# Dummy products of TensorE in small groups behind events, and ScalarE's next table loaded inside the norm, in a four-layer network on eight cores

**Trace summary.** The page is one execution under the profiler, slowest core; times in us unless marked ns, Lnnn a source line. Parts: engine busy times, 40 slices in busy tenths (PEclk is TensorE's granted clock), DMA queues, the critical chain, the costliest instruction groups (busy, mean ns, idle before and its releaser), DMA issues. The chain is left out here.

```text
span 400.2 us, 7405 instructions; the slowest of 8 cores (393.6 to 400.2 us)
## 1 busy us (share of the span) xinstructions
PE 297.7 (74%) x2957; PEld 202.4 (51%) x2957; DVE 193.9 (48%) x583; ACT 162.7 (41%) x297; POOL 19.1 (5%) x35
## 2 busy tenths in 40 slices
PE   0349967875868786998878785777859799766793
PEld 0137753543626454896644373443326577553561
DVE  1436984324244535212363535734664696854333
ACT  3245433444524236653324553332335673333124
POOL 2000210000000003000000000000002000400100
PEclk9988986799998999999699999997868899987558
DMA  8999990000000000000000000000000000000000
GB/s 197 307 344 323 340 324 8 2 2 0 2 0 2 0 2 2 0 2 0 0 2 2 0 2 1 2 2 0 1 0 3 2 2 2 3 4 1 2 0 13
DMA packets 2162, 19.00 MB, mean 47 GB/s; under 512 B 208, under 2 KB 848, under 8 KB 1232
## 3 DMA queue, kind: packets, MB, share of 16 engines
q1 hardware_dynamic: 2128, 18.53, 14.5%
HBM read 18.40 MB, written 0.13 MB: 46 GB/s over the span
## 5 line engine op out<-in xcount | busy, mean ns | idle before, releaser
L262 PE MATMUL PS<-masks 128*128 128x512 bf16 x137 | 42.6, 440 | 11.0 <-PEq L102 8.9
L131 ACT ACT_TABLE_LOAD x29 | 37.2, 1283 | 20.1 <-PEq L102 19.4
L1047 ACT ACTIVATE big<-PS 128x1536 f32<-128x1536 f32 (+1 forms) x20 | 26.4, 1323 | 39.2 <-PE PS L972 39.2
L410 PE MATMUL PS<-w_l_mixer,R 128*128 128x128 f32 x26 | 8.0, 375 | 30.0 <-DVE R L379 18.9
L947 PE MATMUL PS<-masks 128*128 128x256 bf16 (+1 forms) x128 | 21.2, 289 | 11.4 <-DVE qk L1061 6.2
L262 PEld LDWEIGHTS PS<-masks 128*128 128x128 bf16 x137 | 14.0, 110 | 28.3 <-issue 18.9
L1057 DVE TENSOR_REDUCE turned<-PS 128x4 f32<-128x512 f32 (+2 forms) x24 | 20.3, 888 | 12.2 <-PE PS L956 12.2
L410 PEld LDWEIGHTS PS<-w_l_mixer,R 128*128 128x128 f32 x26 | 3.9, 156 | 36.8 <-issue 19.1
L947 PEld LDWEIGHTS PS<-masks 128*128 128x128 bf16 x128 | 10.5, 99 | 19.6 <-DVE qk L1061 9.0
L1037 DVE COPY tmps<-PS 128x256 f32<-128x256 f32 x14 | 6.0, 425 | 29.2 <-PE PS L982 29.2
L1233 ACT ACTIVATE big<-PS,w_l_attend 128x256 f32<-128x256 f32 x32 | 13.6, 477 | 10.5 <-PE PS L1201 10.5
(11 more groups left out here) (340 smaller groups left out, 587.7 us busy)
## 6 DMA issues: line engine op xcount, KB each, us to landing
w_l_up<-in_l_up SPq DMA_DIRECT2D x2, 2048.0 KB, 32.8
w_l_down<-in_l_down SPq DMA_DIRECT2D x2, 2048.0 KB, 39.3
w_l_experts<-in_l_experts SPq DMA_DIRECT2D x1, 3038.0 KB, 14.9
w_l<-in_l SPq DMA_DIRECT2D x1, 2993.5 KB, 52.6
w_l_attend<-in_l_attend SPq DMA_DIRECT2D x1, 1724.0 KB, 21.9
w_l_mixer<-in_l_mixer SPq DMA_DIRECT2D x1, 864.0 KB, 46.3
w_l_mixer<-in_l_mixer SPq DMA_DIRECT2D x1, 529.0 KB, 17.4
w_l_mixer<-in_l_mixer SPq DMA_DIRECT2D x1, 323.5 KB, 5.7
```

Of the source, the lines that this page charges most:

```text
L131: act.activation(net.scratch[:, net.tables:net.tables + 1], net.w["eps"][:, 0:1], func)
L262: pe.matmul(self.PS[:, bank, :], self.ident_bf[:], self.masks[:, 0:512].bitcast(BF16), start=True, stop=True)
L410: ins = pe.transpose(PS[:, 0, t * P:(t + 1) * P], (net.R if tok is None else tok)[:, t, :], w["ident"][:])
L1047: act.activation(ex[g % 2][:, :, 0:cols], PS[:, base:base + 4, 0:cols], ACT.Exp, scale=scale).then_inc(exp_ready, 1)
```

**Timings so far.**

| | before |
|---|---|
| median of 3 runs | 401.94 us (401.73 to 403.37) |
| profiled execution, its own time | 401.99 us |
| its span (slowest core, core 1) | 400.2 us |
| spans of the eight cores | 393.6 to 400.2 us |
| TensorE products busy | 297.7 us (74%) |
| VectorE / ScalarE busy | 193.9 us (48%) / 162.7 us (41%) |
| dummy products (L262) | 137, busy 42.6 us |
| table loads (L131) | 29, 1283 ns each |

**Reference program.**

```python
x = x + _layernorm(_L0_attn_ref(_layernorm(x), ...))   # decay scan, then a small MLP
x = x + _layernorm(_L0_ffn_ref(_layernorm(x), ...))    # 8 experts and a shared one, top 2
x = x + _layernorm(_L1_attn_ref(_layernorm(x), ...))   # two attentions, rope, one local
x = x + _layernorm(_L1_ffn_ref(_layernorm(x), ...))    # twice: attention, 8 gelu experts, top 2
x = x + _layernorm(_L2_attn_ref(_layernorm(x), ...))   # local attention, pair mixing
x = x + _layernorm(_L2_ffn_ref(_layernorm(x), ...))    # 8 linear experts, top 2
x = x + _layernorm(_L3_attn_ref(_layernorm(x), ...))   # gated slot attention, as a scan
x = x + _layernorm(_L3_ffn_ref(_layernorm(x), ...))    # sigmoid routing, 8 bf16 experts, a shared one
```

**Change tried.** In a norm the single group of dummies becomes groups behind the events of each of its steps; new groups stand in the rope projections, routing, pair mixing, the linear experts, the last mixer and ahead of the last experts. In the first section float32 products stand in for the masks. A norm can be given the next stage's table and loads it right behind its last square root; that stage then has no load of its own. `attend` loads the square root's table at its end.

```diff
-WARM_NORM, WARM_ADDED, WARM_OF_NORMED = 5, 4, 2
+WARM_STATS, WARM_VAR, WARM_SD, WARM_ADDED = 3, 2, 2, 6
+WARM_CHOOSE, WARM_PAIRS, WARM_SUMS, WARM_LEVEL = 6, 8, 3, 1
-WARM_PROJECT, WARM_ATTEND, WARM_OUT, WARM_MEAN, WARM_GATE = 4, 2, 1, 3, 8
+WARM_PROJECT, WARM_ATTEND, WARM_OUT, WARM_MEAN, WARM_GATE = 3, 2, 1, 3, 8
...
 keep_warm:
-        if "masks" in self.warm:
-            for i in range(count):
+        for i in range(count):
+            if "masks" in self.warm:
                 pe.matmul(self.PS[:, bank, :], self.ident_bf[:], self.masks[:, 0:512].bitcast(BF16), start=True, stop=True)
+            elif i % 2 == 0:
+                pe.matmul(self.PS[:, bank, 0:2 * P], self.w["ident"][:], self.w["L0a_fc"][:], start=True, stop=True)
...
 norms, ScalarE, behind the square roots:
+            if table is not None:
+                load_table(net, act, table)
             if T is not None:
...
 norms, TensorE:
-                net.keep_warm(pe, sum(WARM_OF_NORMED if of_normed(s) else WARM_ADDED if steps[s][-1] is not None else WARM_NORM
-                                       for s in range(len(steps))))
+                net.keep_warm(pe, WARM_STATS)
+                for s in range(len(steps)):
+                    pe.wait_ge(var_ready, s + 1)
+                    net.keep_warm(pe, WARM_VAR)
+                    pe.wait_ge(sd_ready, s + 1)
+                    net.keep_warm(pe, WARM_ADDED if steps[s][-1] is not None else WARM_SD)
...
 route: (the load_table at the start of ScalarE's part is gone; so in l0mlp, l0_experts,
 project_turned, gelu_experts, l2_experts and l3_mixer, whose norms now have table=...)
             gate_logits(net, pe, 0, gate_w, mean, logits_ready)
+            net.keep_warm(pe, WARM_VAR)
...
 project_rope:
             net.keep_warm(pe, WARM_PROJECT)
+            pe.wait_ge(squared, 1)
+            net.keep_warm(pe, WARM_PROJECT)
+            pe.wait_ge(summed, 1)
+            net.keep_warm(pe, WARM_PROJECT)
+            pe.wait_ge(sd_ready, 1)
+            net.keep_warm(pe, WARM_VAR)
...
 attend, ScalarE's end:
+            load_table(net, act, ACT.Sqrt)
...
 pair mixing of l2_mixer:
+            net.keep_warm(pe, WARM_PAIRS)
...
 l2_experts:
+            pe.wait_ge(exp_ready, 1)
+            net.keep_warm(pe, WARM_CHOOSE, bank=5)
             pe.wait_ge(weights_ready, 1)
...
             weighted_biases(net, pe, E, 7, w["L2f_b"][:], bias_ready)
+            for i in range(4, E * NT, 4):
+                pe.wait_ge(summed, i)
+                net.keep_warm(pe, WARM_SUMS, bank=5)
...
 l3_mixer:
-            pairs(range(4, LAST), 4).then_inc(high_ready, 1)
+            pairs(range(4, LAST), 4)
+            for i in range(3):
+                ins = pe.matmul(PS[:, 7, 3 * P:4 * P], w["ident"][:], w["ident"][:], start=True, stop=True, skip_group_check=True)
+            ins.then_inc(high_ready, 1)
...
                 if n >= LEVELS - NT:
                     diag(n - LEVELS + NT).then_inc(diag_ready, 1)
+                elif n >= 2:
+                    net.keep_warm(pe, WARM_LEVEL, bank=5)
...
             ins.then_inc(turned, 1)
+            net.keep_warm(pe, WARM_CHOOSE)
+            pe.wait_ge(sq_ready, 1)
+            net.keep_warm(pe, WARM_VAR)
+            pe.wait_ge(sd_ready, 1)
+            net.keep_warm(pe, WARM_VAR)
...
 l3_experts:
             pe.matmul(PS[0:HB, SHARED[1], 0:TOK], w["L3f_sup"][:, P:HID], net.UT[:], start=True, stop=True).then_inc(s_up, 1)
+            net.keep_warm(pe, WARM_CHOOSE)
             net.after(pe, "pe")
...
             def down_rows(p):
+                if p == 0:
+                    net.keep_warm(pe, WARM_VAR)
                 pe.wait_ge(h_ready, p + 1)
```

More of the change, by code:

```diff
@@ L312, in _, with norm, norms @@
             net.ends["dve"] = (dve_chain, chain.n)
-def norm(net, src, kind, tok=None, T=None, scale=None, bias=None, add_to=None, before=(), need=()):
-    norms(net, [*before, (src, kind, tok, T, scale, bias, add_to)], need)
+def norm(net, src, kind, tok=None, T=None, scale=None, bias=None, add_to=None, before=(), need=(), table=None):
+    norms(net, [*before, (src, kind, tok, T, scale, bias, add_to)], need, table)
 def last_norm(src, kind, add_to):
     return [(src, kind, None, None, None, None, add_to)]
-def norms(net, steps, need=()):
+def norms(net, steps, need=(), table=None):
     PS, w = net.PS, net.w
@@ L443, in _ @@
             net.ends["pe"] = (turned, 1)
-    norm(net, net.V, "rms", T=net.RT, scale=w["L0a_ffw"][:, 0:1])
+    norm(net, net.V, "rms", T=net.RT, scale=w["L0a_ffw"][:, 0:1], table=ACT.Silu)
     with net.stage("l0mlp", "up hidden down summed") as (block, up, hidden, down, summed):
@@ L460, in _ @@
         def _(act):
-            load_table(net, act, ACT.Silu)
             net.after(act, "act")
@@ L494, in _ @@
         def _(act):
-            load_table(net, act, ACT.Sigmoid if mode == "sigmoid" else ACT.Exp)
             net.after(act, "act")
@@ L622, in l0_experts @@
     w, PS, big = net.w, net.PS, net.big
-    norm(net, net.X, "ln", T=net.UT, before=before, need=("l0_experts",))
+    norm(net, net.X, "ln", T=net.UT, before=before, need=("l0_experts",), table=ACT.Exp)
     n = E + 1
@@ L678, in take_h1 @@
                                bias=w["L0f_b1"][:, u // 2, u % 2:u % 2 + 1]).then_inc(h1_ready, 1)
-            load_table(net, act, ACT.Exp)
             act.wait_ge(centred, 1)
@@ L1285, in l1_experts @@
     w = net.w
-    norm(net, net.U, "ln", T=net.UT, scale=w["L1f_ln1w"][:, l:l + 1], bias=w["L1f_ln1b"][:, l:l + 1], before=before)
+    norm(net, net.U, "ln", T=net.UT, scale=w["L1f_ln1w"][:, l:l + 1], bias=w["L1f_ln1b"][:, l:l + 1], before=before, table=ACT.Exp)
     ready = project_turned(net, l)
@@ L1290, in l1_experts @@
     norm(net, net.U, "ln", T=net.UT, scale=w["L1f_ln2w"][:, l:l + 1], bias=w["L1f_ln2b"][:, l:l + 1],
-         need=(f"l1_up{l}", f"l1_down{l}"))
+         need=(f"l1_up{l}", f"l1_down{l}"), table=ACT.Exp)
     gelu_experts(net, l)
@@ L1301, in l2_mixer, with _ @@
     with net.stage("pairmix", "dve_chain") as (block, dve_chain):
+        @block.tensor
+        def _(pe):
+            net.keep_warm(pe, WARM_PAIRS)
         @block.vector
@@ L1325, in l2_experts @@
     w, PS = net.w, net.PS
-    norm(net, net.X, "ln", T=net.UT, before=before)
+    norm(net, net.X, "ln", T=net.UT, before=before, table=ACT.Exp)
     with net.stage("l2exp", "y_ready summed bias_ready logits_ready centred exp_ready weights_ready turned cwT_ready "
@@ L1438, in of_tile @@
         return ap.rearrange("p (s c) -> p s c", s=HP)[:, :, t * P:(t + 1) * P]
-    norm(net, net.X, "ln", T=net.UT, before=before)
+    norm(net, net.X, "ln", T=net.UT, before=before, table=ACT.Silu)
     with net.stage("l3proj", "projected taken narrow copied wide decay_ready s_ready suffixed u_copied k_copied gate_lin gate_ready multiplied cleared") as (
@@ L1936, in l3_experts @@
     w, PS, big = net.w, net.PS, net.big
-    norm(net, net.X, "ln", T=net.UT, before=before)
+    norm(net, net.X, "ln", T=net.UT, before=before, table=ACT.Sigmoid)
     route(net, "sigmoid", w["L3f_gate"][:], select_bias=w["L3f_eb"][:])
```

**Outcome.** Change in run time: -2.9%.

| | before | after |
|---|---|---|
| median | 402.65 us (401.73 to 405.09) | 391.16 us (390.69 to 393.45) |
| ratio, 95% interval | | 0.9713 (0.9661 to 0.9765) |
| profiled execution, its own time and span | 401.99 us, 400.2 us | 393.45 us, 391.6 us |
| mean of the eight cores' spans | 396.4 us | 388.0 us |
| half clock from layer 1 to the end, mean of the cores | 62.6 us | 7.8 us |

The change made the kernel 2.9% faster.

The account below looks back on a forecast made before the run. One chain of short steps over three engines, TensorE's clock pacing consecutive products. 401.9 - 12 + 2.2 - 0.4 + 0.7 + 0.6 = 393.0, put at 392 us for the slowest core; 385 to 398 in 8 of 10 cases.

Parts of the forecast that it names:

- The change would take 45 of the slowest core's 84 us of half clock: New dummy groups ahead of the last experts and three layers' projections remove 45 of 84 us half clock: 12 us gained.
- One microsecond of half clock costs 0.27 us: Read between cores 1 and 6 before the change: 24 us less half clock was worth 6.5 us, 0.27 for each.
- The moved tables cost 0.24 us in each of nine norms, 2.2 in all, of which 0.4 come back: Table loads moved into nine norms delay taking out the turned rows by about 0.24 us each, 2.2 us; 0.4 returns.
- The sigmoid's 0.4: In the last routing the sigmoid no longer waits for its table, which gives back 0.4 us.
- Norms that start cold lose 0.7 us: Norms whose dummies start at half clock outlast VectorE's chain of 4 us; put at 0.7 us lost.
- fifteen dummies in 3.5 us: In a norm that adds first, fifteen dummies at full clock take about 3.5 us, just inside VectorE's 4 us chain.
- Products among real ones in the last mixer cost 0.6 us: Dummy products put among real ones in the last mixer were expected to cost 0.6 us.
- The slowest core has most half clock to lose, 1 us: The slowest core had most half clock to lose, so the sum of 393.0 was lowered to 392 us.
- The other side, 406 us with every norm waiting behind its dummies at half clock: Clock falls anyway, transposes wait 1 to 2 us behind most norms' dummies: 406 us; slower by over 0.5% given 0.06.

Follow-up runs that it names:

- the two variants: The changed kernel with its norms' dummies from layer 1 on in one group, 401.14 us; the changed kernel without its products among the last mixer's own, 390.95 us.

**Why the prediction came out right.**

The time, 391.16 us, is 0.8 us from the forecast of 392. The main cause of the measured gain is TensorE's granted clock. From layer 1 on the change took 55 of 63 us of half clock away (mean of the eight cores), and that part of the kernel became 12.0 us shorter. With only the ten dummies around the last experts cut to 16 columns, same order and same waits, the clock fell there again and the kernel took 395.8 us; with only the norms' groups put back as one, it took 401.5 us beside 391.3 for the whole change on the same chip. The two parts are not to be added: what the clock costs depends on where it falls.

- *The change would take 45 of the slowest core's 84 us of half clock.* By the record it was 84 on core 1 and is 36 on the slowest core now. Right by the record, which leaves out the first 26 us or more of the kernel before: there it says full clock, and durations say half.
- *One microsecond of half clock costs 0.27 us.* From the first attention of layer 1 to the end, 55 us less of it gave 12.0 us, and 13.1 with the tables' cost put back in: 0.24 for each. That is a mean over very different places. The second expert attention had 5.1 us less and became 2.1 us shorter, because sixteen products back to back waited for nothing but TensorE (3.7 us where they had taken 6.1 on core 1, the first row below). The linear experts had 4.5 us less and gained nothing, because on most cores the half clock had lain behind their eight products, where VectorE's sums and the norm's chain set the time. Where it lay on these products it did cost: on core 2 before the change they took 5.38 us and not 3.68 as on core 4, and the stretch 16.2 us and not 14.6; with the norms' dummies back in one group it was 16.5 us on each core with half clock there. The rows, before the change, cores 1, 2 and 4:

```profile
192.20 6.11 PE L873 MATMUL PS<-UT,w_l_attend 128*128 128x256 f32 x16 [0.75 <-ACT UT L397]
```

```profile
284.19 5.38 PE L1346 MATMUL PS<-w_l_mixer,UT 128*128 128x512 f32 x8
```

```profile
281.50 3.68 PE L1346 MATMUL PS<-w_l_mixer,UT 128*128 128x512 f32 x8
```

  The Trainium skill, "TensorE: Matmul & The Clock Gate", section "Terms", gives the penalty as the throttled time times one minus the clock's ratio, 0.5 us for each microsecond here. By that the 55 us would have been worth 27, an estimate; these runs show 13, so the trace is far below it, since in much of its half clock other engines set the pace.
- *The moved tables cost 0.24 us in each of nine norms, 2.2 in all, of which 0.4 come back.* The direction was right, the size not. With the loads back in their stages the kernel took 390.3 us, about 0.9 less, and each stretch with a table was 0.15 us shorter, 1.35 us in nine as an estimate. The term was mis-sized because the dummy activation was counted in full: the copy begins 0.11 us after its start, not 0.20. The sigmoid's 0.4 did not come back; the last stretch was 0.06 us longer with the moved table.
- *Norms that start cold lose 0.7 us.* One norm, behind the first experts, ran its 19 dummies in 7.1 us, mostly at half clock. The copy behind it came 1.88 us after VectorE's rows were ready, where it had been 0.43 before the change: 1.45 us lost, of which 0.30 were left without the float32 dummies of the first section. Of the later stretches only the one ahead of the first expert attention, whose norm has 19 dummies too, was longer for it: 27.0 us on two cores with half clock there, 26.4 on the other six. The prediction's fifteen dummies in 3.5 us were a little low: by its own row of five in 1.25 us they are 3.75, and the last norm's fifteen took 3.77.
- *Products among real ones in the last mixer cost 0.6 us.* Not settled: without them the kernel took 390.95 us, the same as with them, and the stage varies as much between kernels that share it.
- *The slowest core has most half clock to lose, 1 us.* The right way, and sized too small. With both kernels on one chip the mean of the eight spans fell by 9.4 us and the slowest core's by 11.9.
- *What the sum left out: the first section.* It priced no float32 dummies. They cost 4 us: without them the kernel took 387.1 us, on a chip where the whole change didn't run. In the first two norms real transposes queued behind them, and later the clock was low in places that cost more. In the mean of the cores the terms come to 8.4 us of gain where the sum had 8.9: more from the clock (13 from layer 1 on, 12 forecast), less for the tables, and this omission nearly cancel. So the closeness of the total is partly luck.
- *The other side, 406 us with every norm waiting behind its dummies at half clock.* This happened only in the norms of the first 70 us. Behind them the clock was full in nearly every norm.

**What to carry to other kernels.**

Where short steps of several engines alternate, look for stretches in which TensorE works back to back at half clock, and put a few dummy products behind the events inside the pause ahead of them; price each such stretch by its own rows, as half clock under another engine's chain costs nothing, while 3.4 us of it on the products that such a chain waits for cost 1.7 us in the linear experts. Keep each group short enough at half clock, not only at full, that no real product queues behind it. Try the start-up phase apart: there this change lost a third of what it gained elsewhere. A table load fits in a pause only if it ends before the next copy on ScalarE.

**What the runs showed of the hardware.**

- The granted clock in the profile is not to be trusted ahead of its first change on a core. The same four records of the first MLP, from the timelines: core 1 before the change, core 5 after it, core 0 after it.

```profile
18.80 2.04 PE L450 MATMUL PS<-RT,w_l_mixer 128*128 128x256 f32 x4 [0.66 <-ACT RT L397]
```

```profile
20.59 2.04 PE L459 MATMUL PS<-RT,w_l_mixer 128*128 128x256 f32 x4 [0.66 <-ACT RT L402]
```

```profile
20.22 1.10 PE L459 MATMUL PS<-RT,w_l_mixer 128*128 128x256 f32 x4 [0.66 <-ACT RT L402]
```

  The record gives 1.00, 0.50 and 1.00 for these three; the durations say that the first ran at half clock like the second. In the kernel before, products are slow on all eight cores until 32 to 34 us, and on seven of them the record says 1.00 there. The Trainium skill, "TensorE: Matmul & The Clock Gate", section "What's actually happening", says that "the default state is throttled, and activity releases the throttle". The durations agree with it; the record at the start does not.
- The kernel before took 401.7, 402.5 and 412.4 us (medians) on the chips of three sets of runs, at the same code. The changed kernel took 391.2 and 391.3. On the chip with 412.4 two or four of its cores ran at a mean granted clock of 0.84 to 0.87 in every execution, the others at about 0.91, and the two variants showed nothing of the kind (0.92 or more on every core). Why is open. Only these two variants ran there, so whether the changed kernel is steadier from chip to chip is suggested, not shown. The spread between chips is why a ratio to the kernel before misled in one comparison: variants of such a kernel are to be compared on one chip.
- A load of a table takes 1283 ns in every run, and behind each of the 29 loads ahead of a dummy activation that activation starts 0.01 us later.
